# GpSimd enters a slot only behind the logits of that slot, in a two-layer graph network in f32

### What is the reference?

```python
h = relu(layernorm(x));  x = x + layer0(h, adj, U, w_scale)
h = relu(layernorm(x));  x = x + layer1(h, adj, W, a)

# layer 0
Ws = 0.5 * (W + W.T per graph);  A = sigmoid(U @ U.T);  K = Ws * A
d = rsqrt(max(K.sum(-1), 1e-12));  K = K * d[:, :, None] * d[:, None, :]
return w_scale * (K @ x)

# layer 1
h = inp @ W;  lh = leaky_relu(h, 0.2)
e = (lh @ a[:F])[:, :, None] + (lh @ a[F:])[:, None, :]
dj = 0.8 * adj + 0.2 * e
attention = softmax(where(dj > 0, dj, -1e12), axis=1)
return relu(attention @ h)
```

### What was edited?

In every slot from the third on, GpSimd first waits until the semaphore `s_t` has counted the logits of that slot. It holds for all eight steps. GpSimd's operations and their order stay the same, and no other engine's program is touched.

```diff
@@ -384,6 +384,8 @@
 
             def step(b, l0, more):
                 for j in range(1, TILES):
+                    if j > 2:
+                        pool.wait_ge(s_t, TILES * b + j + 1)
                     if l0:
                         for r in ROWS_AT.get(j, []):
                             row(b + 1, r, SUM_IN.get(r, []))
```

### What does the profiler show before the change?

One profiled execution on the slowest core, in us unless ns is written; L12 is line 12 of the kernel. 1 busy time (PEld: TensorE's weight loads), 2 busy tenths in 40 slices (PEclk: granted clock), 3 DMA queues, 4 the chain that ended last, 5 costly groups with the idle time before them and its releaser, 6 DMA issues. The chain is left out here.

```text
span 1263.8 us, 13829 instructions
## 1 busy us (share of the span) xinstructions
PE 880.7 (70%) x3888; PEld 369.4 (29%) x3888; DVE 1011.5 (80%) x2258; ACT 663.7 (53%) x1546; POOL 897.8 (71%) x582
## 2 busy tenths in 40 slices
PE   8793589465885679655894669846796658947555
PEld 3351234132331224222341324312342213413111
DVE  3422788996989978997889969898789969896994
ACT  5352357543674447553674437743475526755453
POOL 6958986789768887769867897588877698533002
PEclk9796789787996989876996869968898779978767
DMA  6857567865676658665678656775587656443550
GB/s 225 278 171 295 183 221 267 297 238 186 240 290 243 232 203 284 250 240 207 241 254 307 234 200 232 293 250 199 208 280 261 232 207 243 153 152 133 216 184 33
DMA packets 67069, 286.39 MB, mean 227 GB/s; under 512 B 7456, under 2 KB 11680, under 8 KB 50592
## 3 DMA queue, kind: packets, MB, share of 16 engines
q1 hardware_dynamic: 66992, 285.51, 63.5%
HBM read 281.28 MB, written 4.19 MB: 226 GB/s over the span
## 5 line engine op out<-in xcount | busy, mean ns | idle before, releaser
L314 POOL TENSOR_TENSOR k_rows<-pair 128x512 f32<-128x512 f32 (+1 forms) x320 | 463.5, 1471 | 17.9 <-PE work L816 17.9
L697 ACT ACTIVATE exps<-adjt,low 128x512 f32<-128x512 f32 x512 | 332.5, 685 | 153.8 <-DVE adjt L497 153.8
L497 DVE SCALAR_TENSOR_TENSOR adjt<-adjt,dst,exps 128x512 f32<-128x512 f32 x512 | 361.5, 743 | 61.3 <-ACT exps L697 60.1
L912 PE MATMUL acc<-adjt,weighed 128*64 128x512 f32 x1024 | 305.9, 730 | 101.5 <-ACT weighed L708 101.5
L487 DVE CUSTOM_DVE_ANT_0 adjt<-adjt,src_row 128x2048 f32<-128x2048 f32 x128 | 336.8, 2632 | 13.8 <-ACT src_row L677 6.3
L323 POOL TENSOR_TENSOR deg_inv<-deg,minus_half 128x1 f32<-128x1 f32 x128 | 166.1, 1299 | 110.6 <-DVE deg L463 110.6
L452 DVE CUSTOM_DVE_ANT_0 k_rows<-k_rows,gate 128x2048 f32<-128x2048 f32 (+15 forms) x128 | 187.9, 1468 | 43.8 <-POOL k_rows L314 43.8
L837 PE MATMUL acc<-k_rows,scaled 128*64 128x512 f32 (+3 forms) x640 | 188.5, 598 | 46.8 <-ACT scaled L623 46.8
L837 PE MATMUL acc<-left,scaled 128*64 128x512 f32 (+3 forms) x576 | 160.0, 542 | 35.5 <-ACT scaled L623 35.3
L613 ACT ACTIVATE left<-work 128x512 f32<-128x512 f32 (+3 forms) x288 | 147.8, 517 | 35.7 <-PE work L816 35.6
L816 PE MATMUL work<-cst,k_rows 128*128 128x128 f32 x960 | 146.7, 287 | 18.9 <-ACT left L613 9.8
(11 more groups left out here) (63 smaller groups left out, 793.8 us busy)
## 6 DMA issues: line engine op xcount, KB each, us to landing
adjt<-adj_t SPq DMA_DIRECT2D x128, 1024.0 KB, 5.9
pair<-adj_pairs SPq DMA_DIRECT2D x224, 512.0 KB, 4.7
pair<-adj_pairs SPq DMA_DIRECT2D x32, 384.0 KB, 4.7
pair<-adj_pairs SPq DMA_DIRECT2D x32, 256.0 KB, 2.7
x_in<-x_rows SPq DMA_DIRECT2D x8, 512.0 KB, 6.8
pair<-adj_pairs SPq DMA_DIRECT2D x32, 128.0 KB, 2.7
out_rows<-left SPq DMA_DIRECT2D x8, 512.0 KB, 2.7
cst<-consts SPq DMA_DIRECT2D x1, 130.5 KB, 6.8
```

Source lines behind the costliest of these rows:

```text
L314: nc.gpsimd.tensor_tensor(k_rows[:, at:at + w], p[:, 0:w], p[:, w:2 * w], ALU.add).then_inc(s_sum, 1)
L497: nc.vector.scalar_tensor_tensor(a, a, dst[:, j:j + 1], exps[:, (q % 2) * CHUNK:(q % 2 + 1) * CHUNK], ALU.is_lt, ALU.mult, part_sum[:, 4 * ...
L697: nc.scalar.activation(exps[:, (q % 2) * CHUNK:(q % 2 + 1) * CHUNK], adjt[j % ADJT_SLOTS][:, q * CHUNK:(q + 1) * CHUNK], ACT.Exp, bias=low ...
L912: m = pe.matmul(chunk_of(acc1, q), weighed[j % 2][:, :], adjt[j % ADJT_SLOTS][:, q * CHUNK:(q + 1) * CHUNK], start=(j == 0), stop=False)
```

### What were the times without the change?

| | before |
|---|---|
| time, median of 3 runs | 1263.58 us (1260.65 to 1266.25) |
| the profiled execution's own time | 1265.59 us |
| its span | 1263.8 us |
| granted TensorE clock, mean | 0.84 |
| VectorE busy | 1011.5 us, 80% |
| GpSimd busy | 897.8 us, 71% |
| TensorE busy | 880.7 us, 70% |
| ScalarE busy | 663.7 us, 53% |
| DMA, share of 16 engines | 63.5% |
| logits, 128 operations | 336.8 us, 2632 ns each |
| GpSimd's pair adds, 320 operations | 463.5 us, 1471 ns each |
| GpSimd's power of one degree, 128 operations | 166.1 us, 1299 ns each |

### Did it help?

Run time stayed within half a per cent, up by 0.39%.

With the wait the kernel takes 1269.02 us (median of 10 runs, 1266.87 to 1270.66); the kernel before, in 10 runs, takes 1263.84 us. The ratio is 1.0039 (95% interval 1.0024 to 1.0054), which is 3.0 to 6.8 us more.

What follows compares the result with a forecast made beforehand. The prediction took VectorE, with 1011.5 us of work, to carry the step, sharing the path in slots 4 to 7 with a loop through GpSimd, ScalarE and exponentials. Sum: 1263.6 - 4.4 + 6 = 1265.2, say 1266 us, range 1256 to 1276.

Steps and rivals of the forecast that it cites:

- Both larger terms: In slots 4 to 7, a later power costing about 6 us; in slot 10, undisturbed logits gaining 4.4 us.
- That the power was already put behind the logits without costing them anything: Slots 4 to 7: GpSimd's power, 0.54 us alone, begins 0.08 us after the logits and lasts 2.63 us, held up by them.
- The term of the row slots: Slots 4 to 7: with the wait the power ends 0.3 us later; at most 8.4 us, counted as about 6 us.
- The gain in slot 10: Slot 10: the wait puts the adds behind the logits, giving VectorE 0.74 us in each of 6 steps, 4.4 us.
- That the wait does nothing beyond slot 10: Slots 12 to 15: adds meeting slot 12's logits (3.36 us) belong to the slot before, not held; GpSimd comes late, passing the wait.

### Why was the prediction right?

The forecast was 1266 us within 1256 to 1276, with no change beyond 0.5% as the likeliest; measured were 1269.02 us and +0.39%. Both larger terms were seen, a loss of some 6 us and a gain of 4.4 us, and both are in the traces. A third one was missed, 3.3 us in the trace; with the wait that makes it left out the kernel took 1266.18 us. That the sum of the loss matched so closely has some luck in it, as told below.

The main cause of the longer time is the wait in slots 3 to 9. With this part of it alone the kernel took 1271.19 us against 1264.3 (+0.53%). In these slots GpSimd's first operation is the power of a degree, 0.54 us of work. ScalarE's scaling waits for it, and through ScalarE's order so do the exponentials that VectorE masks. In slot 4 VectorE stands idle for them, 0.85 us in the kernel before and 1.08 us with the change. Before, the power started during the logits, stood still until they were over, and ended 0.40 us behind them. With the wait for their end it starts 0.09 us behind them, runs its full 0.55 us and ends 0.64 us behind them. When the same wait was put on the start of the logits, the power again ended 0.40 us behind them and the time was that of the kernel before (ratio 0.9998, 0.9985 to 1.0010).

- **That the power was already put behind the logits without costing them anything: right.** In slot 5 the logits take 2.47 us before and 2.46 us after. Removing that overlap had nothing to give. GpSimd's busy time fell by 95 us, most of it time in which a started operation stood still. The Trainium skill, page "SBUF — State Buffer", section "SBUF: two separate sides", says that of a VectorE operation with two SBUF inputs and a GpSimd operation that reads SBUF, whichever starts first holds the shared pair of ports for the whole instruction while the other waits. The trace agrees in both directions: the power, begun second, grows from 0.54 to 2.59 us and the logits stay as they are; logits begun 1.39 us before the end of a residual operation of GpSimd grow from 2.29 to 3.54 us, which is 0.14 us less than the whole of what was left.
- **The term of the row slots, 0.3 us in slots 4 to 7, about 6 us in all: right in the sum, not in its parts.** The power ends 0.24 us later, and slots 4, 5 and 6 are 0.22 us longer each. The forecast's 0.3 set the end of the logits at 495.4, where the trace has 495.33. Slot 7 got only 0.1 us longer, and slot 8 gave that back. Three slots of 0.22 us make 4.6 us in seven steps. One step lost 0.5 us more, because there the power had begun ahead of the logits. In two of the three traces it lost another 1.3 us in slots 7 and 8, at a lower granted TensorE clock. So the traces come to 6.5 us; against the 6 us that were counted, that is partly luck. The forecast had VectorE waiting for exponentials in slots 4 to 7 alike; that holds in slots 4, 6 and 7. In slot 5 VectorE does not stand idle: its gate multiplication, which grew from 1.09 to 1.30 us beside pair adds that had moved, ends just as the exponentials are ready. The two delays coincide there and were not separated.
- **The gain in slot 10, 0.74 us in each of six steps, 4.4 us: right.** The logits of slot 10 fell from 3.03 to 2.29 us, 4.4 us in the trace. With the wait in slot 10 alone the kernel took 1260.14 us against 1264.3 (ratio 0.9970, 0.9957 to 0.9982).
- **That the wait does nothing beyond slot 10: this step failed.** The forecast said that what runs into slot 12's logits belongs to the slot before and is not held, and that GpSimd comes late to slots 12 to 15. But the slot before, 11, has a wait of its own. It holds a product of 16 columns (0.21 us), which in every step had been done at least 2 us before slot 11's logits began; the two residual operations behind it, of 1024 columns each, start 0.5 to 0.7 us later relative to the logits. The second then reaches further into the logits of slot 12, which take 3.54 instead of 3.02 us, 3.3 us in seven steps. With the wait in slot 11 alone they take 3.54 us, and with every wait but that one 3.02 us and 1266.18 us in all, near the forecast that lacked this term.
- **What stays open.** How much of slot 12's 3.3 us reaches the end is not settled: alone it raised the time by at most 2.8 us (ratio 1.0010, 0.9998 to 1.0022), while taking it out of the whole change brought the ratio from 1.0039 to 1.0020, some 2.4 us with a spread as wide. Around the ends of the steps the lengths jump by a microsecond from step to step in the kernel before too, which is where such a loss could be taken up. That was not shown. In the first six steps of the seven traces, the short slot 15 (10.7 to 10.8 us) has a mean granted TensorE clock of 0.93 to 0.98 of full speed and the long one (12.0 us) of 0.85 to 0.93, so the clock may be behind these jumps; no run separates it.

### What carries over to other kernels?

Here a short operation that was already started and held up when a long one ended was 0.24 us ahead of one that was sent off by a semaphore at that moment; when the short one heads a chain, a wait "so that they do not collide" costs this difference each time. Before such a wait is set, ask for every slot which operation comes first behind it and which of the two started first: in this kernel the wait paid only where GpSimd's operation started first and lengthened the other, as in slot 10 (0.74 us each). And follow what the held engine does next, because a wait on a tiny product moved two large operations into the next slot's logits.

### What did the runs show of the hardware?

The collision is the first one's remaining time, nearly to the figure. Logits that began with 0.87 us of a GpSimd operation left took 0.73 us more than 2.29; with 1.21 us left 1.07 us more, and with 1.39 us left 1.25 us more, 0.14 us less than what was left in all three cases. The masking operation, one input of which lies in PSUM, shows none of this: 743 ns in the mean of 512 in both kernels, and none of them over 750 ns. And busy time of GpSimd hides standing: its power counts as 1299 ns busy in the mean before and 695 ns after, for the same 0.54 us of work, in a kernel that got slower.
